# Attention value products in pairs, and the orders of the start, in a fused attention and feed-forward kernel on one core

### What does this kernel compute?

```python
xn = _layernorm(x, axis=-1)                       # x: (4, 256, 512)
# attention
q = (xn @ wq).reshape(B, T, 32, 16); k = xn @ wk; v = xn @ wv
scores = where(causal, einsum('bqhd,bkd->bhqk', q, k) / sqrt(16), -inf)
probs = softmax(scores, axis=-1)
s = einsum('bhqk,bkd->bqhd', probs, v).reshape(B, T, 512) @ wo
# feed-forward, hidden width 1376, rank 16, SCALING = 2
lin(x, w, a, b) = x @ w.T + (x @ a.T) @ b.T * SCALING
g = silu(lin(xn, w1, A1, B1)) * lin(xn, w3, A3, B3)
g = silu(lin(g, w2, A2, B2))
x = x + s * g
```

### Which lines change?

- The value products of units 2m - 1 and 2m stand together in every second slot, at group 8 instead of 9, and so do their turns. `p0` and `p1` have two copies. An exponential waits for the value products of the unit two before.
- The tangents are written into the tile that the gate fills, the merged w2 over the raw tile that it came from, and the scaled output over `turned`; the tiles `u_t`, `weff` and `on` are gone. The raw tile of a w2 entry is given back after its low part is done, not after the merge.
- In the start, the load of wkv stands behind those of the first four token tiles; GpSimd begins the low parts of the first two wq tiles when four token tiles are normalised; VectorE makes the key and low-rank low parts straight from PSUM and ahead of the queries' low parts; ScalarE makes the copy of the key and value rows after them; all query moves are issued by SyncE, after the spreading of the keys; the first transposes of the values stand ahead of the second key and value product.

```diff
-MAX_AT, MROW_AT, PV_AT, EXP_AT = (0, 3, 5), 11, 9, (9, 11, 12)
+TURN_AT = (0, 0)
+MAX_AT, MROW_AT, PV_AT, EXP_AT = (0, 3, 5), 11, 8, (9, 11, 12)
+def values_at(s):
+    if s == UNITS + 1:
+        return [UNITS - 1]
+    return [s - 3, s - 2] if s % 2 == 0 else []
@@ plan
-             ("bn", 4), ("bn", 5), ("bn", 6), ("bn", 7), ("stats", 2), ("ln", 2),
-             ("kcopy", 0), ("qevict", 0), ("klo", 0), ("ulo", 0), ("spread", 0), ("qmove", 0), ("qevict", 1)]
+             ("bn", 4), ("bn", 5), ("bn", 6), ("bn", 7), ("stats", 2), ("ln", 2), ("ident",),
+             ("kcopy", 0), ("klo", 0), ("ulo", 0), ("qevict", 0), ("qevict", 1), ("vcopy", 0), ("spread", 0), ("qmove", 0)]
...
-    steps += [("kv", 1), ("vt", 0), ("kcopy", 1), ("klo", 1), ("ulo", 1), ("spread", 1), ("qmove", 1), ("lora", 2)]
+    steps += [("vt", 0), ("kv", 1), ("kcopy", 1), ("klo", 1), ("ulo", 1), ("spread", 1), ("qmove", 1), ("lora", 2), ("vcopy", 1)]
...
-            if 0 <= c < UNITS and k == PV_IN.get(s, PV_AT):
-                steps += [("pv", c), ("turn", c)]
+            at_once = [u for u in values_at(s) if u >= 0]
+            if k == PV_IN.get(s, PV_AT):
+                steps += [("pv", u) for u in at_once]
+            steps += [("turn", u) for n, u in enumerate(at_once) if k == TURN_AT[n] + PV_IN.get(s, PV_AT)]
@@ tiles
-        weff = sb("weff", [P, 2, 512])
-        u_t = sb("u_t", [P, 2, 512])
-        p0 = sb("p0", [P, 2, 2, 2, SEQ])
-        p1 = sb("p1", [P, 2, 4, P])
-        on = sb("on", [P, SEQ])
+        p0 = sb("p0", [P, 2, 2, 2, 2, SEQ])
+        p1 = sb("p1", [P, 2, 2, 4, P])
@@ SyncE
-                    elif old[0] == "w":
+                    elif old[0] in ("w", "w2"):
                         sp.wait_ge(w_lo, low_no[old] + 1)
-                    elif old[0] == "w2":
-                        sp.wait_ge(merged, old[1] + 1)
...
-                    if k == 0 and part == 0:
-                        continue
...
-            load_raw(0)
             load_x(2)
             load_x(3)
+            load_raw(0)
@@ ScalarE
-                    nc.scalar.copy(kv_rows[:, cols], aux(step)[0:KV_ROWS, :]).then_inc(kv_copied, 1)
                     nc.scalar.copy(kst[0:QK_ROWS, cols], aux(step)[0:QK_ROWS, :]).then_inc(k_hi, 1)
...
+                elif kind == "vcopy":
+                    act.wait_ge(u_lo, half + 1)
+                    nc.scalar.copy(kv_rows[:, cols], aux(("kv", half))[0:KV_ROWS, :]).then_inc(kv_copied, 1)
...
-                elif kind == "qmove" and step[1] == 0:
-                    act.wait_ge(q_hi, 1)
-                    for blk in (0, 2):
-                        for e in range(2):
-                            act.dma_start(q_rows(0, e, blk), q_source(0, e, 0)).then_inc(q_moved[0], 16)
...
-                        nc.scalar.activation(u_t[:, half, :], bank[2 * half][:, :], ACT.Tanh,
+                        nc.scalar.activation(g_src(half, t), bank[2 * half][:, :], ACT.Tanh,
...
-                    if k == 0 and u >= 1:
-                        wait_filled(act, ("pv", u - 1))
+                    if k == 0 and u >= 2:
+                        wait_filled(act, ("pv", u - 2))
@@ VectorE
+                elif kind == "ident":
+                    dve.wait_ge(const_in, 16)
+                    for rows in ROWS:
+                        last = nc.vector.tensor_copy(ident_r[rows, :], ident[rows, rows])
+                    last.then_inc(ident_ready, 1)
...
-                    nc.vector.tensor_tensor(kst[32:QK_ROWS, cols], kv_rows[32:QK_ROWS, cols],
+                    nc.vector.tensor_tensor(kst[32:QK_ROWS, cols], aux(("kv", half))[32:QK_ROWS, :],
...
-                        out=u_part(1).bitcast(F32R), in0=kv_rows[UPPER:KV_ROWS, cols], scalar=LORA_SCALE,
+                        out=u_part(1).bitcast(F32R), in0=aux(("kv", half))[UPPER:KV_ROWS, :], scalar=LORA_SCALE,
...
-                        if k >= 2:
-                            dve.wait_ge(w_lo, low_no[("w2", k - 2)] + 1)
                         nc.vector.scalar_tensor_tensor(
-                            out=weff[:, k % 2, :], in0=aux(step, e), scalar=LORA_SCALE,
+                            out=raw[:, n % RAW_RING, :], in0=aux(step, e), scalar=LORA_SCALE,
...
+                    on = turned[:, 0:SEQ]
                     link(nc.vector.tensor_tensor(
-                        on[:].rearrange("p (b e c) -> p e b c", b=8, e=2), v[:, :, :, 0:HDIM],
+                        on.rearrange("p (b e c) -> p e b c", b=8, e=2), v[:, :, :, 0:HDIM],
@@ GpSimd
                 elif kind == "w":
+                    if step[1] == "wq" and step[2] < 2:
+                        pool.wait_ge(xn_ready, EARLY_TILES)
                     split_low(step)
```

More of the change, by code:

```diff
@@ L288, in mixed_block_kernel @@
         warm = sb("warm", [P, 1])
-        y = p0[:].rearrange("p a e b q -> p (a e b q)").rearrange("p (n t) -> p n t", n=4)
+        y = p0[:, 0].rearrange("p a e b q -> p (a e b q)").rearrange("p (n t) -> p n t", n=4)
+        zeros = oT[:, 2, 0:512]
         const_in = sem("const_in")
@@ L361, in wait_read @@
                 "xt": lambda i: (xlo_ready, i + 1),
-                "kv": lambda half: (u_hi, half + 1),
+                "kv": lambda half: (kv_copied, half + 1),
                 "vt": lambda half: (v_ready, half + 1),
@@ L406, in split_src @@
         def split_src(entry):
+            tile = raw[:, raw_no[entry] % RAW_RING, :]
             if entry[0] == "w2":
-                return weff[:, entry[1] % 2, :]
-            tile = raw[:, raw_no[entry] % RAW_RING, :]
+                return tile
             if entry[1] == "wkv":
@@ L781, in pv @@
                 for j in range(4):
-                    pe.matmul(ps[32 * j:32 * j + 32, :], vext[:, kt, :], p0[:, j // 2, :, j % 2, :],
+                    pe.matmul(ps[32 * j:32 * j + 32, :], vext[:, kt, :], p0[:, u % 2, j // 2, :, j % 2, :],
                               start=True, stop=False)
@@ L785, in pv @@
                     out = ps[32 * j:32 * j + 32, :].rearrange("p (e q) -> p e q", e=2)[:, :, P:2 * P]
-                    mm = pe.matmul(out, vext[:, kt + 1, :], p1[:, :, j, :], start=False, stop=True)
+                    mm = pe.matmul(out, vext[:, kt + 1, :], p1[:, u % 2, :, j, :], start=False, stop=True)
                 mm.then_inc(aux_filled, 1)
@@ L832, in idle @@
             def idle(n):
-                pe.matmul(bank_pair[1][:, 1, 0:n], u_t[:, 0, 0:P], u_t[:, 0, 0:n], start=True, stop=True)
+                pe.matmul(bank_pair[1][:, 1, 0:n], zeros[:, 0:P], zeros[:, 0:n], start=True, stop=True)
             def bridge(step):
@@ L885, in _ @@
             act.wait_ge(warm_ready, 1)
-            nc.scalar.activation(warm[:], u_t[:, 0, 0:1], ACT.Sqrt)
+            nc.scalar.activation(warm[:], zeros[:, 0:1], ACT.Sqrt)
             for step in steps:
@@ L918, in _ @@
                                          scale=LORA_SCALE).then_inc(u_hi, 1)
+                elif kind == "vcopy":
+                    half = step[1]
+                    cols = slice(half * HALF, (half + 1) * HALF)
+                    act.wait_ge(u_lo, half + 1)
+                    nc.scalar.copy(kv_rows[:, cols], aux(("kv", half))[0:KV_ROWS, :]).then_inc(kv_copied, 1)
                 elif kind == "qevict" or kind == "q" and step[1] >= 2:
@@ L947, in _ @@
                     wait_filled(act, step)
-                    if k == 0 and u >= 1:
-                        wait_filled(act, ("pv", u - 1))
+                    if k == 0 and u >= 2:
+                        wait_filled(act, ("pv", u - 2))
                     if k == 0:
-                        out = p1[:].rearrange("p e j q -> p e (j q)")
+                        out = p1[:, u % 2].rearrange("p e j q -> p e (j q)")
                     else:
-                        out = p0[:, k - 1].rearrange("p e j q -> p e (j q)")
+                        out = p0[:, u % 2, k - 1].rearrange("p e j q -> p e (j q)")
                     nc.scalar.activation(out, aux_both(step)[:, :, :], ACT.Exp, scale=SCORE_SCALE
@@ L979, in _ @@
                         act.wait_ge(f_read, n - 1)
-                    nc.scalar.activation(u_t[:, n % 2, :], bank[d][:], ACT.Tanh, scale=0.5).then_inc(ftanh, 1)
+                    nc.scalar.activation(gate_tile(half, d), bank[d][:], ACT.Tanh, scale=0.5).then_inc(ftanh, 1)
         @block.vector
@@ L1018, in layernorm @@
                                             ALU.subtract, ALU.mult).then_inc(xn_ready, 1)
-            nc.vector.memset(u_t[:, 0, :], 0.0).then_inc(warm_ready, 1)
+            nc.vector.memset(zeros, 0.0).then_inc(warm_ready, 1)
             nc.vector.memset(kst[32:UPPER, :].bitcast(F32), 1.0).then_inc(k_ones, 1)
@@ L1047, in _ @@
                     cols = slice(half * HALF, (half + 1) * HALF)
[L1048 to L1053, removed]
+                    wait_filled(dve, ("kv", half))
                     dve.wait_ge(k_hi, half + 1)
-                    nc.vector.tensor_tensor(kst[32:QK_ROWS, cols], kv_rows[32:QK_ROWS, cols],
```

(20 more changed lines are left out.)

### What did one profiled run look like?

How to read it: one execution, slowest core, us unless ns; L and a number is a source line. 1 busy time by engine, 2 the same in 40 slices (tenths; PEclk the granted TensorE clock), 3 DMA queues, 4 the chain that set the end, 5 groups by cost and what they waited for, 6 DMA issues and landing times.

```text
span 325.1 us, 6967 instructions
## 1 busy us (share of the span) xinstructions
PE 310.7 (96%) x2583; PEld 244.8 (75%) x2583; DVE 217.6 (67%) x768; ACT 125.2 (39%) x201; POOL 133.8 (41%) x127
## 2 busy tenths in 40 slices
PE   7698899999999999999999999998998999999996
PEld 3586678878887877888787788766786768687885
DVE  7966577682867868387686829698875763371554
ACT  3445511505153341515335161546546175552000
POOL 1433272602333350236165336548886222595000
PEclk9989999999999999999999999999999999999999
DMA  6926357120811341072164104824621000120362
GB/s 215 329 100 109 70 100 157 34 68 2 118 50 34 96 73 34 1 136 36 54 97 98 56 0 94 172 68 105 126 69 36 1 4 0 59 72 2 101 192 98
DMA packets 15849, 26.53 MB, mean 82 GB/s; under 512 B 2324, under 2 KB 3700, under 8 KB 15816
## 3 DMA queue, kind: packets, MB, share of 16 engines
q1 hardware_dynamic: 15496, 25.56, 32.8%
q10 hardware_dynamic: 320, 0.52, 0.9%
HBM read 16.83 MB, written 2.10 MB: 58 GB/s over the span
## 4 chain that ended last, share of the span: by engine, by line
PE 82%; DVE 8%; DMA 3%; SPq 3%; issue 2%; ACT 1%; DVEq 0%
PE bank L705 31%; PE bank L814 19%; PE bank_pair L782 5%; PE bank_pair L593 4%; PE bank_pair L595 4%; PE bank_pair L594 4%; PE bank_pair L769 3%; PE bank_pair L733 2%; PE bank_pair L786 2%; SPq L512 2%; PE bank_pair L626 2%; PE bank_pair L766 2%; PE bank_pair L740 2%; DMA ust<-g 2%; DMA g<-in_x 1%
## 5 line engine op out<-in xcount | busy, mean ns | idle before, releaser
L705 PE MATMUL bank<-xsplit,w 64*128 64x512 f32 x1056 | 138.8, 392 | 0.8 <-DVE g L1100 0.8
L705 PEld LDWEIGHTS bank<-xsplit,w 64*128 64x128 f32 x1056 | 103.8, 185 | 13.4 <-issue 1.7
L1116 DVE CUSTOM_DVE_ANT_0 bank_pair<-bank_pair,mask 128x256 f32<-128x256 f32 (+1 forms) x256 | 82.7, 391 | 27.9 <-PE bank_pair L733 26.7
L1236 POOL TENSOR_SCALAR_AFFINE_SELECT p<-p 128x512 f32<-128x512 f32 (+1 forms) x48 | 38.1, 798 | 102.7 <-ACT p L954 102.5
L954 ACT ACTIVATE p<-bank_pair 128x1024 f32<-128x1024 f32 x48 | 48.4, 1026 | 51.3 <-PE bank_pair L766 50.1
L814 PE MATMUL bank<-w,xsplit 64*128 64x512 f32 x336 | 41.7, 390 | 0.3 <-PE bank L814 0.2
L1203 POOL TENSOR_TENSOR w<-raw,w 128x512 fp32r<-128x512 f32 x22 | 28.3, 1292 | 24.4 <-ACT w L867 24.3
L814 PEld LDWEIGHTS bank<-w,xsplit 64*128 64x128 f32 x336 | 32.4, 184 | 6.4 <-issue 1.5
L1116 DVE DVE_READ_ACCUMULATOR2_ANT rowmax<- 128x1 f32 x256 | 35.6, 139 | 0.0
L936 ACT ACTIVATE u_t<-bank 128x512 f32<-128x512 f32 x22 | 13.2, 599 | 48.2 <-PE bank L714 48.1
L1097 DVE SCALAR_TENSOR_TENSOR u_t<-u_t,bank 128x512 f32<-128x512 f32 x22 | 15.0, 683 | 15.1 <-ACT u_t L936 15.1
(11 more groups left out here) (118 smaller groups left out, 428.2 us busy)
## 6 DMA issues: line engine op xcount, KB each, us to landing
raw<-in_w13T SPq DMA_DIRECT2D x22, 256.0 KB, 3.3
stack<-qsplit SPq DMA_DIRECT2D x44, 128.0 KB, 4.5
raw<-in_w2T SPq DMA_DIRECT2D x11, 256.0 KB, 3.0
g<-in_x SPq DMA_DIRECT2D x8, 256.0 KB, 5.2
raw<-in_xT SPq DMA_DIRECT2D x8, 256.0 KB, 3.0
outT<-p SPq DMA_DIRECT2D x7, 256.0 KB, 2.0
raw<-in_wq SPq DMA_DIRECT2D x4, 256.0 KB, 5.2
stack<-mrow SPq DMA_DIRECT2D x64, 4.0 KB
```

What stands on the lines that cost most here:

```text
L705: mm = pe.matmul(bank[2 * half + w][:, :], w13[rows, t % 2, w, w_part, c * P:(c + 1) * P], x_parts(c, half)[m_part][rows], start=not strai ...
L1116: last = nc.vector.tensor_tensor_reduce(out=scores, in0=scores, in1=m, scale=1.0, scalar=-3.0e38, op0=ALU.add, op1=ALU.max, accum_out=out)
L1236: nc.gpsimd.affine_select(out=v, in_=v, compare_op=ALU.is_ge, fill=0.0, base=0, pattern=[[0, nh], [1, P]], channel_multiplier=-1).then_inc ...
```

### How fast was the old version?

| what | value |
|---|---|
| median of 3 executions | 326.57 us (326.53 to 327.92) |
| profiled execution, its own time | 326.88 us |
| span of its trace | 325.1 us |
| TensorE (PE) busy | 310.7 us, 96% of the span |
| VectorE (DVE) busy | 217.6 us, 67% |
| GpSimd (POOL) busy | 133.8 us, 41% |
| ScalarE (ACT) busy | 125.2 us, 39% |
| chain that ended last | PE 82%, DVE 8%, DMA 3%, DMA issue (SPq) 3%, issue 2%, ACT 1% |

### What was expected?

TensorE, busy 310.7 of 325.1 us, was taken to bound the kernel. From 326.6 us, 3 for the start and 1 for joins came off and 0.5 was added: 323.1 us; predicted 323.0, range 321.0 to 325.4 us.

### What happened to the run time?

The edit cost 0.97% of the run time.

The changed kernel takes 330.74 us in the median of 14 executions (326.92 to 331.92), the kernel before 326.94 us in as many. The ratio is 1.0097, with a 95% interval of 1.0073 to 1.0121: slower by 1%, where 323.0 us was forecast. The ratio is of the fast executions alone, which leaves out the slowest of the changed kernel, so it is not the quotient of the two medians.

The account below looks back on a forecast made before the run.

Parts of the forecast that it names:

- counterweight: In the paired slots, two turns hold VectorE some 4 us, so gates, bank releases and w2 tiles come late: 0.5 us lost.
- TensorE bounds the kernel: Whole kernel: TensorE is busy 310.7 of 325.1 us; only shortening its work or few waits, mostly in first 40 us, helps.
- GpSimd held back frees VectorE: At the start, holding GpSimd until the second pair of token tiles is normalised brings TensorE's low parts 1.8 us earlier.
- The wait of 1.24 us for the low-rank rows: At the start, low parts of keys and low-rank rows come some 2 us earlier, which should remove this TensorE wait.
- the 3 us that the sum has for the start: Gain counted for the new start as a whole: about 3 us.
- Seven joins at 0.15 us: Value products: joining bursts saves filling and draining at seven borders, 0.15 us each, so 1 us.
- The strongest way to the other side: Double turn delays a gate 0.6 us in eight slots; later wkv load and moved GpSimd work eat start's gain: 328.4 us.

### Why was the prediction wrong?

The main cause: putting the value products of two units together makes TensorE wait, and that costs more than the new start and the joins (the bursts of two units put end to end) bring. With the pairing alone undone, one unit's value products in every slot again, the kernel took 325.26 us, 0.9946 of the kernel before (0.9916 to 0.9975); with it, 330.74 us, 1.0097 (1.0073 to 1.0121). So the new start and the tiles in place bring about 1.8 us, and the pairing loses about 5.5 us.

The step that failed is the counterweight: two turns in one slot "hold VectorE for some 4 us", counted as 0.5 us. In its place the runs show about 6.5 us: the 5.5 us that the pairing loses, and the 1 us or so that its joins bring. The sum looked only at the slot that gets work, and not at the one that loses it.

- A slot without value products is 1.4 us shorter for TensorE, while what else it has to bring about stays as long. In the first such place that shows, at 112 us, TensorE wants a gate that VectorE makes behind twelve row maxima, and waits 1.14 us. At 205 us it wants queries whose transfers started 2.76 us earlier than before, where it comes 4.47 us earlier: it waits 1.66 us. In the kernel before TensorE waited at neither place. SyncE had stood still for GpSimd ahead of a weight load that comes before those query moves; with that load moved behind them, and nothing else changed, the wait at 205 us was gone, and the kernel took 326.86 us.
- The double turn itself costs mostly in one stretch. VectorE's timeline in the changed kernel, with GpSimd's line (POOL) beside it:

```profile
217.52 0.71 DVE L1142 STREAM_TRANSPOSE turned<-bank_pair 128x512 f32<-128x512 f32 x1
...
218.55 0.43 DVE L1148 TENSOR_TENSOR turned<-turned,rden 128x256 f32<-128x256 f32 x1
...
219.56 0.72 DVE L1142 STREAM_TRANSPOSE turned<-bank_pair 128x512 f32<-128x512 f32 x1
...
220.39 1.29 POOL L1253 TENSOR_TENSOR w<-g,w 128x512 fp32r<-128x512 f32 x1
220.60 1.36 DVE L1148 TENSOR_TENSOR turned<-turned,rden 128x256 f32<-128x256 f32 x1
...
223.04 0.69 DVE L1103 SCALAR_TENSOR_TENSOR g<-g,bank 128x512 f32<-128x512 f32 x1
223.65 1.28 DVE L1083 SCALAR_TENSOR_TENSOR raw<-bank_pair,raw 128x512 f32<-128x512 f32 x2
```

  The bank of the second unit is free at 220.28 us (219.56 + 0.72), which holds up the maxima row for 0.56 us. The gate and the merged w2 come behind the second turn, and TensorE's wait for the merge grows from 0.93 to 1.62 us. The scaling of the second unit took 1.36 us there, beside GpSimd, against 0.43 us for the first. The one scaling that stands at this place in the kernel before took 0.85 us:

```profile
219.78 0.85 DVE L1143 TENSOR_TENSOR on<-turned,rden 128x256 f32<-128x256 f32 x1
```

  So 0.51 us of the later merge is a longer operation and not a second one. It looks like what GpSimd did to VectorE in the start; no run took GpSimd's operation away, so this is not shown.
- These four waits, beyond what stood there before, are 1.14 + 1.66 + 0.56 + 0.69 = 4.05 us; a fifth, 0.77 us for exponentials at 237 us, stands for one of 0.47 us before. In the profiled execution two of them were followed by a fall of TensorE's granted clock to its lower level, 1.2 of 2.4 GHz, which took 1.7 us each. That is 7.5 us with the four waits, and the joins give about 1 us back, which leaves 6.5 us; the profiled spans of the kernels with and without the pairing differ by 328.2 - 322.0 = 6.2 us.

The forecast did not reckon with the clock at all. The spread goes with it: the changed kernel took 326.92 us in its one execution at a mean granted clock of 0.998, 327.89 us in one at 0.995, 329.2 to 330.6 us in five at 0.988 to 0.990, and 330.9 to 331.9 us in seven at 0.984. At a clock of 0.998 and more, the pairing costs 326.92 - 323.8 = 3.1 us, by one execution against two; the rest of the 5.5 us goes with the lower clock, so with falls that come more often. Why they come more often here was not settled: with the old start put back the same waits of 1.65 us were followed by no fall in the profiled execution. The Trainium skill, "TensorE: Matmul & The Clock Gate", section "What's actually happening", says that the default state is throttled and activity releases the throttle, and that the hardware's watch runs freely, not from the start of a kernel; the traces agree in that falls come in or right behind idle time (the granted clock is 1.00 while TensorE waits at 204 us and 0.50 from 206 us on), and that about the same idle time, 1.65 us, can bring none.

The other steps, one by one:

- "TensorE bounds the kernel", and waits lie mostly in the start: right, and the reason why the new waits are paid in full.
- GpSimd held back frees VectorE: right. The operation on two elements a row went from 1.27 to 0.16 us and the two normalised tiles from 1.91 to 1.01 us; the low part that TensorE needs came 1.7 us earlier (12.98 for 14.70 us), where 1.8 us were counted. The Trainium skill, "SBUF — State Buffer", section "Who interferes with whom", has VectorE and GpSimd share a pair of ports as an exclusive lock, which tensor_scalar can take; these rows agree.
- The wait of 1.24 us for the low-rank rows shrank to 0.26 us: right. But the first queries then stood behind those rows in SyncE, and TensorE waited 2.60 us for them. With the first query moves on two queues again this wait was gone, but TensorE waited 3.32 us for the low-rank rows, and the kernel took 331.01 us. The 4.6 us won by then came down to 3.3 us at 59 us into the span, and of those, 1.7 us are a fall of the clock that the execution before had at 14.6 us. So the 3 us that the sum has for the start were too much: with the tiles in place it brings the 1.8 us above, and at executions near full clock about 2.4 us (323.8 us in two for 326.2 us in seven of the kernel before).
- Seven joins at 0.15 us: right. One join shows 0.14 us (2.72 us for two units against 2 x 1.43), and from unit 2 to unit 4, with one join between, the kernel gained 0.10 us.
- The strongest way to the other side, 328.4 us: the direction and the double turn were named, but as 0.6 us in each of eight slots, with the start's gain eaten. The start's gain held in part, and the waits were four, of 0.56 to 1.66 us beyond what stood there, two of them in the other slots.

### What carries over to other kernels?

Work that is bundled out of every second stage shortens the stages that it leaves: read, in those, how much slack stands between the engine that sets the time and each transfer or engine that feeds it, and take the smallest as what can be moved. Here the queries had almost none, and 1.4 us of removed work came back as 1.66 us of waiting. On an engine that is 96% busy, a wait of one to two microseconds is also to be priced with a possible fall of its clock (1.7 us here in the slots, about 3 us at the start in two of the kernels run), and such a kernel is compared over executions at the same granted clock.

### What did the runs show of the hardware?

- The length of a wait alone did not decide whether TensorE's clock fell. In the changed kernel's profiled execution falls followed waits of 1.66 and 1.62 us, but not one of 2.60 us; with the old start two waits of 1.65 us were followed by none, and with the first query moves on two queues neither were those of 1.63 and 1.68 us. At the start, a wait of 2.65 us for the first queries brought a fall when one load had been moved, and one of 2.64 us none with the pairing undone.
- A fall took 1.7 us of full clock in the slots of the changed kernel. It took twice that, 3.4 us, some 0.4 us of it while TensorE still waited, at the start of two others: with one load moved (granted clock 0.75 from 34 to 36 us, 0.50 to 40 us, 0.54 to 42 us), and with the first query moves on two queues (0.88 from 30 to 31 us, 0.50 to 36 us, 0.60 to 38 us).
- Six transfers of 32 KB issued by SyncE landed 2.0 us after their issue in the median, and 4.7 us after it when ScalarE issued four transfers of 128 KB from 23.2 us on, beside them. The Trainium skill, "DMA: Bandwidth & Descriptors", section "Issuing engines are not separate DMA queues", says that transfers issued by several engines run on the same 16 DMA engines and interleave, so that only issue time is saved; this case agrees, and shows that the earlier wanted transfer can lose by it: TensorE's wait for the low-rank rows went from 0.26 to 3.32 us.
